# A PSUM copy of the node rows for the node MLP's distance, paid for with one bank of the turned output

**Trace summary.** How to read it: one execution, slowest core, us unless ns; L and a number is a source line. 1 busy time by engine, 2 the same in 40 slices (tenths; PEclk the granted TensorE clock), 3 DMA queues, 4 the chain that set the end, 5 groups by cost and what they waited for, 6 DMA issues and landing times. The chain is left out here.

```text
span 4706.4 us, 89828 instructions
## 1 busy us (share of the span) xinstructions
PE 3444.6 (73%) x19665; PEld 2662.8 (57%) x19752; DVE 3504.0 (74%) x12073; ACT 2428.6 (52%) x6675; POOL 3420.4 (73%) x3543
## 2 busy tenths in 40 slices
PE   4655567658778777769999688855556567776998
PEld 3444466655555555545555567645555555555887
DVE  6666666665444688868988677759999978787888
ACT  1111288874444466655555577755555532222888
POOL 6777677767777677767777677757777757774788
PEclk8788799988999999989999899977777779988999
DMA  5555455546777566645544577744444457775666
GB/s 151 150 150 149 127 158 157 159 146 191 211 210 209 180 204 201 200 150 129 133 132 129 170 215 214 213 124 102 104 103 102 102 154 220 217 213 182 195 224 197
DMA packets 479354, 785.69 MB, mean 167 GB/s; under 512 B 131725, under 2 KB 208408, under 8 KB 479196
## 3 DMA queue, kind: packets, MB, share of 16 engines
q1 hardware_dynamic: 365820, 545.48, 36.0%
q0 software_dynamic: 109760, 235.43, 21.4%
q10 hardware_dynamic: 3616, 3.10, 0.2%
HBM read 493.72 MB, written 289.92 MB: 167 GB/s over the span
## 5 line engine op out<-in xcount | busy, mean ns | idle before, releaser
L135 POOL DMA_INDIRECT e_src<-tmp_x,all_src_idx x784 | 740.8, 945 | 284.6 <-issue 233.2
L135 POOL DMA_INDIRECT n_agg<-tmp_agg,all_last_idx x784 | 742.3, 947 | 282.5 <-issue 238.4
L135 POOL DMA_INDIRECT e_src<-tmp_table,all_src_idx x392 | 418.9, 1069 | 156.0 <-issue 110.6
L135 POOL DMA_INDIRECT n_peak<-tmp_peak,all_last_idx x392 | 391.5, 999 | 139.2 <-issue 119.1
L514 ACT ACTIVATE n_out<-n_y,n_shift,n_rs 128x128 f32<-128x128 f32 x1176 | 480.6, 481 | 0.0
L135 POOL DMA_INDIRECT e_src<-in_x,all_src_idx x392 | 381.9, 974 | 130.7 <-issue 119.2
L135 POOL DMA_INDIRECT n_agg<-tmp_att,all_last_idx x392 | 369.9, 944 | 145.8 <-issue 114.0
L1284 PE MATMUL e_ps_y<-e_basis,e_xT 128*128 128x512 f32 x784 | 354.0, 594 | 0.0
L1805 PE MATMUL e_ps_h<-all_ident,e_src 128*128 128x128 f32 x392 | 93.2, 383 | 297.8 <-issue 237.2
L897 DVE TENSOR_TENSOR_SCAN e_run<-e_gate,e_run,e_ps_h 128x512 f32<-128x512 bf16 x97 | 124.1, 1279 | 241.0 <-PE e_ps_h L942 241.0
L1349 DVE SCALAR_TENSOR_TENSOR e_part<-e_ps_y,e_coef,e_part 128x128 f32<-128x128 f32 x784 | 236.1, 343 | 72.9 <-ACT e_part L1323 65.0
(11 more groups left out here) (345 smaller groups left out, 11479.0 us busy)
## 6 DMA issues: line engine op xcount, KB each, us to landing
tmp_x<-n_out SPq DMA_DIRECT2D x294, 256.0 KB
n_x<-tmp_x SPq DMA_DIRECT2D x294, 256.0 KB
tmp_agg<-e_out SPq DMA_DIRECT2D x196, 256.0 KB
tmp_peak<-e_out SPq DMA_DIRECT2D x98, 512.0 KB, 3.2
tmp_table<-n_tab SPq DMA_DIRECT2D x98, 272.0 KB
tmp_att<-e_out SPq DMA_DIRECT2D x98, 272.0 KB
n_own<-tmp_table SPq DMA_DIRECT2D x98, 272.0 KB
e_keep<-tmp_keep SPq DMA_DIRECT2D x196, 128.0 KB
```

The source lines that it names most:

```text
L135: pool.indirect_dma_start(out[:, k * width:(k + 1) * width], None, table, bass.IndirectOffsetOnAxis(ap=index[:, k:k + 1], axis=0)).then_in ...
```

**Starting point.**

| what | value |
|---|---|
| median of three runs | 4704.83 us |
| profiled execution: its time, its span | 4708.1 us, 4706.4 us |
| `node_mlp` in the span, about | 1560 to 2090 us |
| 1720 to 1820 us: busy TensorE, VectorE, ScalarE, GpSimd | 78.85, 83.50, 65.73, 76.55 us |
| the same stretch: granted TensorE clock, DMA share | 1.00, 0.67 |
| one gather of the minima on GpSimd, shortest kind in the timeline; gap after each | 0.95 us, 0.30 us |
| VectorE tensor_tensor on 128x512, L1159 (both from SBUF), L1161 (one from PSUM) | 694 ns, 695 ns |

**Reference program.**

```python
ef = diffs + relu(concat([x[dst] - x[src], e_feat]) @ W_edge + b_edge)
maxes = segment_max(ef, dst)            # 0 where a node has no edge
y = x + (x + relu(concat([x, maxes]) @ W_mlp + b_mlp))
x = layernorm(y)
```

**Change tried.** ScalarE gets one more stage at the end of its list: it copies the node rows of chunk t into a PSUM bank of their own, and VectorE's distance, at the next step, reads that bank in place of the SBUF tile. For this bank the turned MLP output `ps_b` has one bank and no longer two.

```diff
-        ps_b = [r.ps(f"b{i}") for i in range(2)]
+        ps_b = r.ps("b")
+        ps_rows = r.ps("rows")
...
             def back(c, q, u):
                 pe.wait_ge(s_hid, c + 1)
-                if reused(c, 2):
-                    pe.wait_ge(s_y, c - 1)
+                if reused(c, 1):
+                    pe.wait_ge(s_y, c)
...
+            def copy_rows(c, q, u):
+                act.wait_ge(s_x[u], 16 * (q + 1))
+                if reused(c, 1):
+                    act.wait_ge(s_far, c)
+                act.activation(ps_rows[:, :], x[:, u, :], ACT.Copy).then_inc(s_rows, 1)
...
-            run_chunks(act, (deviation, 5), (copy, 0), (copy_most, 2), (hidden, 3), (normalise, 6))
+            run_chunks(act, (deviation, 5), (copy, 0), (copy_most, 2), (hidden, 3), (normalise, 6), (copy_rows, 0))
...
             def distances(c, q, u):
-                dve.wait_ge(s_x[u], 16 * (q + 1))
+                dve.wait_ge(s_rows, c + 1)
                 dve.wait_ge(s_peak[u], 16 * K * (q + 1))
-                dve.tensor_tensor(four(far[:, u % 2, :]), four(x[:, u, :]), part(u, 0), ALU.subtract).then_inc(s_far, 1)
+                dve.tensor_tensor(four(far[:, u % 2, :]), four(ps_rows[:, :]), part(u, 0), ALU.subtract).then_inc(s_far, 1)
...
-                dve.scalar_tensor_tensor(y[:, u, :], x[:, u, :], 2.0, ps_b[u % 2][:, :], ALU.mult, ALU.add).then_inc(s_y, 1)
+                dve.scalar_tensor_tensor(y[:, u, :], x[:, u, :], 2.0, ps_b[:, :], ALU.mult, ALU.add).then_inc(s_y, 1)
```

More of the change, by code:

```diff
@@ L1018, in node_mlp @@
         s_up = r.sem("up")
+        s_rows = r.sem("rows")
         s_far = r.sem("far")
@@ L1101, in back @@
                 pe.wait_ge(s_hid, c + 1)
-                if reused(c, 2):
-                    pe.wait_ge(s_y, c - 1)
+                if reused(c, 1):
+                    pe.wait_ge(s_y, c)
                 for k in range(K):
-                    ins = pe.transpose(ps_b[u % 2][:, k * F:(k + 1) * F], hid[:, u % 2, k * P:(k + 1) * P], S["ident"][:, :])
+                    ins = pe.transpose(ps_b[:, k * F:(k + 1) * F], hid[:, u % 2, k * P:(k + 1) * P], S["ident"][:, :])
                 ins.then_inc(s_back, 1)
```

**Outcome.** Change in run time: +0.34%.

The changed kernel takes 4715.11 us (median of 15 runs, 4709.26 to 4718.99), the kernel before 4698.02 us in 15 runs of the same comparison (4687.46 to 4710.43). The ratio is 1.0034, 95% interval 1.0025 to 1.0043: slower by a third of a per cent, 17 us.

What follows compares the result with a forecast made beforehand. GpSimd's gathers were taken to bound the stage at 5.22 us a chunk; the loop through the copy takes over at 5.28 us, about 6 us more over 98 chunks, giving 4711 us in a range of 4688 to 4733 us.

Steps and rivals of the forecast that it cites:

- new loop: From VectorE's maximum through TensorE, `hidden`, `normalise`, the copy and the distance to the next maximum: about 5.28 us a chunk.
- The loop's length: Maximum to `hidden` 3.80 us, `normalise` 2.13, copy 0.58, distance to maximum's end 3.99: 10.50 us over two chunks.
- the gathers would get free: GpSimd's gathers, held by the distance at 1.38 us, fall to 0.95 us; possible gain 0.22 us a chunk, 21 us.
- the single bank costs nothing: The turned output's one bank is emptied in the step before it is written again and should cost nothing.
- the pace before: Four GpSimd gathers a chunk at 1.306 us, gaps included, were taken to set 5.22 us a chunk.
- forecast step: Loop through the copy against GpSimd's pace: 5.28 less 5.22 is 0.06 us a chunk, about 6 us over 98 chunks.
- the case that the new loop has slack: If the loop through the copy has unseen slack and GpSimd alone sets the pace, the kernel ends at about 4684 us.

**Why the prediction was right, and where its sum was off.**

The forecast was no change clear of noise, 4711 us in a range of 4688 to 4733 us; 4715.11 us came out, slower by 17 us where 6 us were forecast. That the time was met to 4 us is in part luck: the forecast started from 4704.83 us, the median of three runs, 6.8 us above the median of fifteen, and its step was 11 us too small.

**The main cause.** The stage's time is set by a new loop through the copy, which runs at 5.26 us a chunk where the kernel before took 5.03 or 5.18 us. ScalarE works its list in order, and the copy of the rows was put behind `hidden` and `normalise`, of which the first waits for TensorE, which waits for VectorE's maximum of the step before. So the distance, which needs the copy, waits about 1 us in every chunk (83.0 us over 84 chunks). With the copy moved ahead of `hidden`, and all else of the change kept, the kernel took 4697.27 us, not measurably different from the kernel before, and the stage 520.6 us, not the 541.6 us of the changed kernel. With the copy made twice the stage took 24.7 us more, half of the added 0.52 us a chunk, which is the share that a loop of two chunks charges.

**The loop's length was right.** 10.50 us and two hand-overs over two chunks, 5.28 us a chunk, were forecast from rows of the kernel before; the changed kernel shows 10.52 us in its timeline, and 5.26 us a chunk over the whole stage, 5.29 us from its 15th chunk to its 85th.

**That the gathers would get free was right.** They were to fall to 0.95 us; the mean went from 1001 to 945 ns. With the distance reading SBUF again, and the copy kept, the mean was 980 ns and the stage 541.58 us, the same as without this edit (541.59 us): the freed time is hidden behind the loop.

**That the single bank costs nothing was right.** The kernel before with this one edit took 4698.66 us, a ratio of 0.9997 (0.9984 to 1.0010).

**The step that was mis-sized is the pace before.** The forecast let GpSimd bound this stage at 5.22 us a chunk, read from the middle of one execution, and it held for that one: there a gather often started under the distance and took up to 1.46 us. For that execution the forecast step of 0.06 us a chunk is right, since the middle of the changed stage runs at 5.29 us. But in a second execution of the same kernel the stage took 521.3 us and not 534.6 us, at 5.03 us a chunk over the whole stage: after some 140 us the distance had slipped ahead of the gather, and VectorE waited for TensorE. From 5.03 us to the 5.26 us of the whole changed stage are 0.23 us, 22 us over 98 chunks, where the forecast had 5.28 less 5.22, 6 us in all. The 17 us of the medians lie between the 7.0 and the 20.3 us by which the changed stage exceeds the two profiles of the kernel before. How often the kernel before falls into either rhythm, and what starts it, stays open; three profiles (two of it, one with the single bank, at 5.02 us) are too few.

**What was to be gained was smaller than named.** The forecast gave 4684 us for the case that the new loop has slack: gathers alone at 5.0 us a chunk, 21 us off 4704.83 us. With the copy moved ahead, the loop had slack, every gather took about 0.95 us, and the pace was 5.02 us, set by the loop between VectorE's maximum and TensorE's product (VectorE waited 0.79 us a chunk for it). That pace is nearly the forecast one, and yet the kernel took 4697.27 us, not measurably less than the kernel before, since that one reaches 5.03 us in its better rhythm without any copy. As far as these profiles show, the most that the change could win was the worse rhythm, 13 us of the stage and not in every execution.

**What to carry to other kernels.**

On engines that run their stages in a fixed order, ask of each new operation not only how long it is but what stands ahead of it in the list and what that waits for: the same 0.58 us copy cost 21 us of the stage at the end of the list and nothing in the gap before `hidden`. The length of a loop over several chunks can be read before anything is run, by adding starts and ends around it in the timeline and dividing by the chunks that pass. The pace that it is compared with needs more than one profile where the runs of the kernel spread wider than the effect: the runs here went from 4687 to 4710 us for a forecast step of 6 us, and a second profile showed a second rhythm, 13 us shorter.

**What the runs showed of the hardware.**

A gather issued by GpSimd is held when it begins while VectorE runs a tensor_tensor with both operands in SBUF: 1.38 and 1.44 us, and up to 1.46 us in this stage, where those outside the distance take 0.95 us. In the kernel before, those that begin within 0.03 us of the distance's start keep their 0.95 us; there it is the distance that is a little longer, 0.70 to 0.76 us in place of 0.69 us. With one operand in PSUM it is not; this is the changed kernel's timeline, 1700 to 1750 us:

```profile
1721.59 0.69 DVE L1167 TENSOR_TENSOR n_far<-n_ps_rows,n_peak 128x512 f32<-128x512 f32 x1 [1.22 <-ACT n_ps_rows L1128]
...
1721.69 0.95 POOL L135 DMA_INDIRECT n_peak<-tmp_peak,all_last_idx  x1 [0.30 <-issue]
```

The gather begins 0.10 us into the distance and keeps its 0.95 us; in the kernel before, one that began 0.08 us into the distance, at 1706.18, took 1.44 us. None of the 392 gathers of the changed stage takes more than 0.96 us. With only this operand put back to SBUF, the longest takes 1.47 us. What a held gather loses is about what is left of the distance less 0.13 us: 0.43 us with 0.56 us left at 1804.98, 0.49 us with 0.61 us left at 1706.18. The Trainium skill, "SBUF — State Buffer", section "Who interferes with whom", says that a VectorE instruction with two SBUF inputs contends with a GpSimd instruction that reads SBUF; the two traces agree for this gather. The same section reports that a probe did not see tensor_tensor stall a DMA, and infers as the reason that tensor_tensor takes only the read interface of the shared ports, while the generating of descriptors needs the write interface; for an indirect gather the 1.44 us against 0.95 us say otherwise.

The other surprise is that such holds can go on or die out: in one trace of the kernel before they lasted the whole stage (gathers of 1016 ns in the mean still from 1990 to 2040 us), in another they were all but gone by 1710 us (956 ns from 1710 to 1780 us), with no difference in the code.
